# Masked-layer projections in three rounded passes, head-value products in one step, and a new step order

### What does this kernel compute?

```python
# layers 0, 1 (second half) and 2: a masked graph attention layer, one weight W (256x256) each
h = inp @ W                                   # "project"
e = leaky_relu(h @ a1 + (h @ a2).T)           # f1 and f2: two more columns of the same product
att = softmax(where(adj > 0, e, -big))        # 256x256 per sample
out = att @ h                                 # "mix"
# layer 1 begins with relu(x @ mlp1), an unmasked attention of width 512, relu(. @ mlp2) ("down")
# layer 3: four heads of width 64
s = (q @ k.T) * scale; att = softmax(where(adj, s, -inf)); out = (att @ v) @ Wo + bo
out = layernorm(out) * gamma + beta
```

### Which lines change?

The weights of the three masked projections are split into a high and a low part at the start, with their two extra columns. The steps `turn` 0 and 2 now also write a high and a low part of the normalised input (`norm_low` 0 and 2 are new VectorE steps), and `down` writes its output twice on ScalarE, with two new steps for the low part (`down_low`, one half on GpSimd, one on VectorE). `project` becomes three passes, and for layers 0 and 2 tile 1 goes first. `mix_heads` on TensorE becomes one step, after `turn_inv`. `norm` and `inv_t` move into other buffers. All values of `STARTS` are new, with 147 steps; in the new order the TensorE steps `scores` 0 and `scores` 1 stand next to each other.

```diff
 def turn_parts(i):
-    return [(PE, "turn", i), (ACT_E, "turn", i)] + [(DVE, "norm_low", i)] * (i in (1, 3))
+    return [(PE, "turn", i), (ACT_E, "turn", i), (DVE, "norm_low", i)]
...
-       (PE, "down", 0), (PE, "down", 1), (ACT_E, "down", 0), (ACT_E, "down", 1)]
+       (PE, "down", 0), (PE, "down", 1), (ACT_E, "down", 0), (POOL, "down_low", 0), (ACT_E, "down", 1), (DVE, "down_low", 0)]
...
-       (PE, "mix_heads", 0), (PE, "turn_inv", 0), (ACT_E, "turn_inv", 0), (PE, "mix_heads", 1), (DVE, "mix_heads", 0),
+       (PE, "turn_inv", 0), (ACT_E, "turn_inv", 0), (PE, "mix_heads", 0), (DVE, "mix_heads", 0),
...
+            def tile_order(g):
+                return (0, 1) if g == 1 else (1, 0)
...
             def down(f, s, n, before):
                 act.wait_ge(down_mm, nth(n, 2, 1 + f))
-                act.activation(low_t[s][:, f, :], banks[s][f][:, 0:NODES], ACT.Relu, bias=b_down[:, f:f + 1])\
-                    .then_inc(low_t_ready, 1)
+                for out in (low_t, down_high):
+                    act.activation(out[s][:, f, :], banks[s][f][:, 0:NODES], ACT.Relu, bias=b_down[:, f:f + 1])\
+                        .then_inc(low_t_ready, 1)
...
+            def down_low_(_, s, n, before):
+                dve.wait_ge(low_t_ready, nth(n, 4, 4))
+                dve.tensor_tensor(down_low[s][:, 1, :], low_t[s][:, 1, :], down_high[s][:, 1, :].bitcast(F32),
+                                  ALU.subtract).then_inc(down_low_second, 1)
...
             def project(g, s, n, before):
-                src = low_t[s] if g == 1 else norm_t[s]
+                parts = (down_high[s], down_low[s]) if g == 1 else (norm_high[s], norm_low[s])
...
-                for t in range(T):
-                    for k in range(KT):
...
-                        mm = pe.matmul(banks[s][t][:, 0:F + 2], src[:, k, tile(t)], w_gat[g][:, k, :],
-                                       start=(k == 0), stop=(k == KT - 1))
-                    mm.then_inc(h_mm[g], 1)
+                def highs(t):
+                    for k in range(KT):
...
+                        by_high(banks[s][t][:, 0:F + 2], [of_both(parts, ALL, k, tile(t))], [of_both(w_gat[g], ALL, k, ALL)],
+                                "lhs", first=(k == 0))
+
+                def lows(t):
+                    by_low(banks[s][t][:, 0:F + 2], [of_both(parts, ALL, k, tile(t)) for k in range(KT)],
+                           [of_both(w_gat[g], ALL, k, ALL) for k in range(KT)], "lhs").then_inc(h_mm[g], 1)
+
+                if g == 1:
+                    highs(0)
+                    highs(1)
+                    pe.wait_ge(down_low_first, n)
+                    pe.wait_ge(down_low_second, n)
+                    lows(0)
+                else:
+                    highs(1)
+                    pe.wait_ge(norm_low_ready[g], n)
+                    lows(1)
+                    highs(0)
+                lows(g == 1)
...
-            def mix_heads(i, s, n, before):
...
+            def mix_heads(_, s, n, before):
+                pe.wait_ge(head_t_ready[0], nth(n, 2, 2))
+                pe.wait_ge(head_t_ready[1], nth(n, 2, 2))
+                for i in range(HEADS // 2):
+                    for u in range(T):
+                        for r in range(2):
...
```

More of the change, by code:

```diff
@@ L133, in sems @@
             return [sem(f"{name}{i}") for i in range(n)]
-        w_gat = [sb(f"w_gat{g}", [P, KT, F + 2]) for g in range(3)]
         def parts_of(name, shape):
             return sb(name + "_high", shape, F32R), sb(name + "_low", shape, F32R)
+        w_gat = [parts_of(f"w_gat{g}", [P, KT, F + 2]) for g in range(3)]
+        gat_a = sb("gat_a", [P, 3, KT, 2])
         w_up = parts_of("w_up", [P, KT, H])
@@ L176, in bass_graph_layers @@
         y_out = lanes("y_out", [P, T, F])
-        norm = lanes("norm", [P, T, F])
         norm_t = lanes("norm_t", [P, KT, NODES])
@@ L208, in bass_graph_layers @@
         hid_low = over("hid_low", [P, HT, NODES], "probs", 2 * TILE)
+        down_high, down_low = over("down_high", [P, KT, NODES], "hid_t"), over("down_low", [P, KT, NODES], "hid_t", TILE)
         q_high, q_low = over("q_high", [P, KT, NODES], "hid_t"), over("q_low", [P, KT, NODES], "hid_t", TILE)
         k_high, k_low = over("k_high", [P, KT, NODES], "h_buf", TILE), over("k_low", [P, KT, NODES], "low_t")
-        inv_t, att_t = norm, low_t
+        norm = [b[:, HEADS - 1, :, :] for b in probs]
+        inv_t = [b[:, 0:KT, :] for b in hid_t]
+        att_t = low_t
         inv_wide = [b[:, :, :].rearrange("p k n -> p (k n)").rearrange("p (t h d) -> p t h d", t=T, h=HEADS)
@@ L218, in wide_of @@
             return buf[:, :, :, :].rearrange("p h t n -> p (h t n)")
+        stage_gat = [y_out[g][:, :, :] for g in range(3)]
         stage_full = wide_of(probs[3])[:, 0:HT * H].rearrange("p (k f) -> p k f", k=HT)
@@ L238, in bass_graph_layers @@
         turned, norm_t_ready = sems("turned", 4), sems("norm_t_ready", 4)
-        norm_low_ready = {1: sem("norm_low_ready1"), 3: sem("norm_low_ready3")}
+        norm_low_ready = sems("norm_low_ready", 4)
         h_mm, h_ready = sems("h_mm", 3), sems("h_ready", 3)
@@ L254, in bass_graph_layers @@
         full_mixed, full_exp, full_elu, full_sum = (sem(n) for n in ("full_mixed", "full_exp", "full_elu", "full_sum"))
-        down_mm, low_t_ready = sem("down_mm"), sem("low_t_ready")
+        down_mm, low_t_ready, down_low_first, down_low_second = (
+            sem(n) for n in ("down_mm", "low_t_ready", "down_low_first", "down_low_second"))
         qk_mm, qk_high_ready = sems("qk_mm", 2), sems("qk_high_ready", 2)
@@ L283, in bass_graph_layers @@
         WEIGHTS = {
-            "first": [(setup_adj, adj.rearrange("(p t) j -> p t j", t=T)), (w_gat[0][:, :, 0:F], rows(W0)),
+            "first": [(setup_adj, adj.rearrange("(p t) j -> p t j", t=T)), (stage_gat[0], rows(W0)),
                       halves_of(a0, 0)],
@@ L288, in bass_graph_layers @@
             "down": [(stage_down, rows(mlp2_w)), (b_down[:, :], column(mlp2_b))],
-            "gats": [(w_gat[1][:, :, 0:F], rows(W_hand)), halves_of(a_hand, 1), (w_gat[2][:, :, 0:F], rows(W2)),
+            "gats": [(stage_gat[1], rows(W_hand)), halves_of(a_hand, 1), (stage_gat[2], rows(W2)),
                      halves_of(a2, 2)],
@@ L302, in bass_graph_layers @@
         ALL3 = (slice(None),) * 3
-        SPLITS = {"up": [(w_up, ALL3, stage_up)], "full": [(w_full, (slice(None), slice(None), slice(2, H + 2)), stage_full)],
+        FIRST_F = (slice(None), slice(None), slice(0, F))
+        SPLITS = {"first": [(w_gat[0], FIRST_F, stage_gat[0])], "up": [(w_up, ALL3, stage_up)], "full": [(w_full, (slice(None), slice(None), slice(2, H + 2)), stage_full)],
                   "down": [(w_down, ALL3, stage_down)],
+                  "gats": [(w_gat[g], FIRST_F, stage_gat[g]) for g in (1, 2)],
                   "heads": [(w, ALL3, stage) for w, stage in zip((w_q, w_k, w_v), stage_qkv)]}
@@ L308, in bass_graph_layers @@
         CONSTANTS = 5
-        FOLDS = {"first": 2 * KT, "full": 2 * KT + 2 * HT + 2, "gats": 6 * KT + 2 * HT + 2}
+        FOLDS = {"first": 2 * KT + 2, "full": 2 * KT + 2 * HT + 4, "gats": 6 * KT + 2 * HT + 8}
+        def tile_order(g):
+            return (0, 1) if g == 1 else (1, 0)
         def run(engine, steps, setup):
@@ L394, in hid_low_ @@
                                    ALU.subtract).then_inc(hid_low_first[i], 1)
+            def down_low_(_, s, n, before):
+                pool.wait_ge(low_t_ready, nth(n, 4, 2))
+                pool.tensor_tensor(down_low[s][:, 0, :], low_t[s][:, 0, :], down_high[s][:, 0, :].bitcast(F32),
+                                   ALU.subtract).then_inc(down_low_first, 1)
             def beta_(_, s, n, before):
@@ L410, in out @@
                     .then_inc(y_ready, 1)
-            run(POOL, {"rstd": rstd_, "hid_low": hid_low_, "finish": finish, "finish_full": finish_full, "beta": beta_,
+            run(POOL, {"rstd": rstd_, "hid_low": hid_low_, "finish": finish, "finish_full": finish_full,
+                       "down_low": down_low_, "beta": beta_,
                        "out": out},
-                {("rstd", 1): remainders("up"), ("hid_low", 0): remainders("full"),
-                 ("finish_full", 0): remainders("down"), ("rstd", 2): remainders("heads")})
+                {("rstd", 0): remainders("first"), ("rstd", 1): remainders("up"), ("hid_low", 0): remainders("full"),
+                 ("finish_full", 0): remainders("down", "gats"), ("rstd", 2): remainders("heads")})
         @block.scalar
@@ L431, in turn @@
                 act.wait_ge(turned[l], n)
-                dst = norm_t[s] if l in (0, 2) else norm_high[s]
-                act.activation(wide(dst), banks[s][l == 1][:, :], ACT.Relu).then_inc(norm_t_ready[l], 1)
+                act.activation(wide(norm_high[s]), banks[s][l == 1][:, :], ACT.Relu).then_inc(norm_t_ready[l], 1)
             def up(half, s, n, before):
@@ L450, in project @@
             def project(i, s, n, before):
```

(62 more changed lines are left out.)

### What did one profiled run look like?

The page is one execution under the profiler, slowest core; times in us unless marked ns, Lnnn a source line. Parts: engine busy times, 40 slices in busy tenths (PEclk is TensorE's granted clock), DMA queues, the critical chain, the costliest instruction groups (busy, mean ns, idle before and its releaser), DMA issues.

```text
span 2919.3 us, 56959 instructions
## 1 busy us (share of the span) xinstructions
PE 2774.3 (95%) x20224; PEld 2484.4 (85%) x20224; DVE 2316.9 (79%) x8110; ACT 2267.7 (78%) x6023; POOL 966.1 (33%) x1231
## 2 busy tenths in 40 slices
PE   4899999999999999999999999999999999999996
PEld 4788888888888888888888888888888888888884
DVE  4778878878878878878778778788788788788774
ACT  3678778778787787787787787787787787787783
POOL 2233333333333333333333333333333333333322
PEclk9999999999999999999999999999999999999998
DMA  3000000000000000000000000000000000000000
GB/s 105 4 12 16 8 16 16 8 16 16 8 16 16 9 16 16 8 15 16 8 16 16 9 15 16 8 16 16 8 16 16 9 15 16 9 16 8 5 9 11
DMA packets 24587, 43.23 MB, mean 15 GB/s; under 512 B 3696, under 2 KB 6512, under 8 KB 24304
## 3 DMA queue, kind: packets, MB, share of 16 engines
q1 hardware_dynamic: 24304, 39.60, 4.4%
HBM read 22.81 MB, written 16.78 MB: 14 GB/s over the span
## 4 chain that ended last, share of the span: by engine, by line
PE 92%; DVE 6%; ACT 1%; issue 1%; POOL 0%; DMA 0%; POOLq 0%; SPq 0%; DVEq 0%
PE banks L790 15%; PE banks L797 14%; PE banks L803 14%; PE banks L798 13%; PE banks L842 12%; PE banks L815 11%; PE banks L1010 4%; PE banks L989 4%; DVE probs L742 3%; PE banks L854 2%; PE banks L1021 1%; PE banks L874 1%; DVE probs_t L564 1%; DVE norm L656 0%; ACT probs L525 0%
## 5 line engine op out<-in xcount | busy, mean ns | idle before, releaser
L375 POOL TENSOR_TENSOR var_eps<-mean_var,eps 128x2 f32<-128x2 f32 x256 | 55.6, 217 | 1025.3 <-DVE mean_var L645 1025.2
L790 PE MATMUL banks<-h_buf,probs_t 128*128 128x256 f32 x1536 | 377.7, 382 | 0.7 <-ACT probs_t L477 0.7
L815 PE MATMUL banks<-ident,probs 128*128 128x128 f32 x2048 | 307.2, 278 | 11.1 <-DVE probs L700 7.7
L790 PEld LDWEIGHTS banks<-h_buf,probs_t 128*128 128x128 f32 x1536 | 277.2, 193 | 30.0 <-ACT probs_t L477 1.4
L506 ACT ACTIVATE h_full_high<-banks 128x256 fp32r<-128x256 f32 x256 | 98.0, 383 | 253.6 <-PE banks L803 253.5
L797 PE MATMUL banks<-w_full_high,hid_high 128*128 128x258 f32 (+1 forms) x1024 | 282.2, 307 | 8.4 <-DVE w_full_low L584 7.8
L815 PEld LDWEIGHTS banks<-ident,probs 128*128 128x128 f32 x2048 | 234.3, 141 | 44.9 <-issue 15.6
L691 DVE SCALAR_TENSOR_TENSOR probs<-probs 128x256 f32<-128x256 f32 x512 | 262.4, 546 | 5.7 <-ACT probs L465 0.7
L387 POOL TENSOR_TENSOR x_cur<-x_cur,probs 128x256 f32<-128x256 f32 x128 | 91.3, 733 | 530.7 <-DVE probs L723 530.5
L471 ACT ACTIVATE probs<-probs,shift 128x256 f32<-128x256 f32 x512 | 256.6, 510 | 13.3 <-DVE probs L691 13.3
L798 PE MATMUL banks<-w_full_low,hid_high 128*128 128x258 f32 (+1 forms) x1024 | 258.2, 283 | 0.0
(11 more groups left out here) (151 smaller groups left out, 9269.6 us busy)
## 6 DMA issues: line engine op xcount, KB each, us to landing
x_in<-in_x_dram SPq DMA_DIRECT2D x64, 256.0 KB, 3.0
out_dram<-y_out SPq DMA_DIRECT2D x64, 256.0 KB, 3.2
probs_t<-in_L_gnn_mlp_w_dram SPq DMA_DIRECT2D x2, 512.0 KB, 7.5
probs<-in_L_gnn_W_fc_dram SPq DMA_DIRECT2D x1, 1024.0 KB, 8.8
w_gat<-in_L_gnn_W_dram SPq DMA_DIRECT2D x2, 256.0 KB, 5.3
probs_t<-in_L_gnn_a_dram SPq DMA_DIRECT2D x2, 256.0 KB, 6.9
hid_t<-in_L_gnn_a_fc_dram SPq DMA_DIRECT2D x1, 512.0 KB, 9.1
probs<-in_adj_dram SPq DMA_DIRECT2D x1, 256.0 KB, 3.3
```

The costliest lines, as they stand in the source:

```text
L790: mm = pe.matmul(out, a, b, start=(k == 0), stop=(k == len(lhs) - 1))
L815: tr = pe.transpose(bank[:, b * 2 * P + a * P:b * 2 * P + (a + 1) * P], src[:, a, b * P:(b + 1) * P], ident[:, :])
```

### How long did it take before?

| | before |
|---|---|
| time, median of 3 (lowest to highest) | 2919.81 us (2919.52 to 2920.84) |
| profiled execution, its time / its span | 2921.27 / 2919.3 us |
| TensorE (PE) busy | 2774.3 us, 95% |
| VectorE (DVE) busy | 2316.9 us, 79% |
| ScalarE (ACT) busy | 2267.7 us, 78% |
| GpSimd (POOL) busy | 966.1 us, 33% |
| chain that ended last, by engine | PE 92%, DVE 6%, ACT 1%, issue 1% |
| granted TensorE clock, mean | 0.991 of full speed |

### Did it help?

New time over old: 1.0163, so slower.

The changed kernel takes 2967.42 us (median of 4, 2964.91 to 2972.61), and the kernel before took 2920.32 us in the same comparison: a ratio of 1.0163, with a 95% interval of 1.0146 to 1.0181. It is slower by 47 us. The profiled execution took 2966.04 us, its span is 2964.2 us.

The account below looks back on a forecast made before the run. The prediction took TensorE to bound the kernel. From 2919.8 us it took off 75 us for the cheaper projections and added 35 us for the wait between the score steps, giving 2880 us, range 2840 to 2920 us.

Parts of the forecast that it names:

- What bounds the kernel: Whole kernel: TensorE bounds it, busy 95% of the span and 92% of the chain, so its savings per sample count.
- The other term: TensorE between the two score steps: the new order makes the wait 0.55 us longer per sample, 35 us in all.
- The wait between the score steps: TensorE, waiting for VectorE to reduce the first heads: the whole 1.7 us becomes a wait, 1.14 us before.
- The saving of the passes: Three projections on TensorE: about 4.25 us instead of 5.44, 1.2 us less per sample, 75 us over 64 samples.
- The added work on VectorE: Low parts: 88 us for the normalised input, some 25 for half of down_low; VectorE rises to about 85%, below TensorE.
- The way to the other side: VectorE's layer 2 low part between score reductions: TensorE waits over 1 us more per sample, near 2945 us; slower: chance 0.16.

### Why was the prediction wrong?

The prediction was 2880 us, within 2840 to 2920, and faster; measured are 2967 us, slower by 47.

**What bounds the kernel.** The prediction took TensorE as the bound, since it was busy 95% of the span and made up 92% of the chain, and so took 75 us off for the cheaper projections in full. This step failed, and it is nearly the whole error: with the new order and without the passes the kernel took 2961.9 us, with them 2967.4, so 75 us of gain became 5.5 us of loss. The other term, 35 us for the new order, came out at 41 us. One sample's period has two halves: in one TensorE never rests, and in the half around the attention scores it alternates with VectorE, which was busy there for 91% before the change and 98% after it. Neither the average of 79% before nor the 85% that was forecast shows it. TensorE's busy time did fall, by 37.9 us, but its idle time rose by 82.8 us.

**The main cause** of the slowdown is the new step order. With it, joined head-value products and float32 projections, the kernel took 2961.9 us, 41 of the 47 us. Within it, one step counts most: the changed kernel with the transposition of layer 2 put back between the two score steps took 2936.1 us, 31.3 us less. The remaining 15 us against the kernel before are start and end: the first scores start 9 us later, and the last three samples take 8 us more, while the steady period is as short as before (43.92 against 43.97 us).

**The wait between the score steps.** The prediction made it 1.7 us per sample with nothing left between them, 35 us more in all. It is 1.72 us, and the total rose by 37.0 us, so as a wait this term was right. That its 35 us came so near the 41 us of the whole order is partly luck. With the new order and float32 projections a period at full clock grew by 0.32 us only (44.29 against 43.97 us), some 20 us in all; about as much again comes from terms that the prediction did not have, a later start, a longer end and the granted clock. The clock fell in some periods only in the kernels with the standstill of 1.72 us. In the changed kernel this happened ten times in the steady stretch and cost about 1.0 us each time.

**The saving of the passes.** The prediction had 0.4 us per projection, 75 us in all, from twelve passes that take 1.41 us in the chain. In the timeline of the same trace these passes take 1.70 us from their first start to the step behind them (1509.22 to 1510.92 us), because the first pass starts while the matmuls ahead of it are still under way, and the chain counts that overlap with those matmuls. The projection of layer 2 measures 1.54 us instead of 1.75, or 0.29 us less with the transposition ahead of it, so 0.4 us was too large by about a quarter. What failed more is that little of it arrives. In the old order, with VectorE spared the new low parts (the third pass then reads the high part), two projections in passes brought 12 us, where the prediction's figure gives 44 and what they save at their own place, 0.6 us per sample, gives 38.

By the Trainium skill (FP8 and Floating Point Precision, section TensorE Precision Notes) a true float32 product takes four passes through the array; three would then be 1.31 us of the 1.75, as an estimate from that page. The trace shows less of a gain, 1.54 us, as the first pass behind a float32 transposition takes 0.21 us and the eleven others 0.12 each, where the estimate has 0.11.

**The added work on VectorE.** The prediction set it aside because VectorE stays below TensorE on average. In the old order the two low parts alone made the difference between 2964.7 and 2908.0 us, 56.8 us, where the work itself is 77 us at 0.60 us each. Both lay in the chain, that of layer 2 between the reductions of the two score steps. The whole change in the old order, with the steps put in by hand, took 2996.9 us. So the passes as they are made here, with their low parts on VectorE, gained nothing in either order that was run.

**The way to the other side** that the prediction named, VectorE's low part of layer 2 between the two reductions, is such a cost in the old order. In the changed kernel it is not the cause: without that low part it took 2965.6 us, the same within the runs. There it fills a place in which VectorE would wait for the second scores.

**Where the saving goes in the new order.** A period at full clock is 0.15 us shorter with the passes than without them (44.14 against 44.29 us), some 9 us in all. The first scores come 4.3 us later with them, and in the steady stretch of the profiled executions the clock falls ten times with them and three times without. TensorE's busy time falls from 2757.0 to 2736.4 us, but its idle time rises from 200.7 to 227.8 us, for ScalarE's copy of a projection (13.7 us) and VectorE's low parts (9.7 us) among others.

**What stays open.** Moving one of ScalarE's copies to end TensorE's wait for it made the kernel with the transposition back 62 us slower, as it delayed the row additions of layer 1, with which VectorE's full half begins. Whether some order makes the whole change faster than before was not tried further. Why the clock falls in some periods and not in others with the same wait is open too, and so is what the joined head-value products do by themselves.

### What carries over to other kernels?

Cut a period into stretches before an engine's saving is counted, and follow it to the end of the period: here 0.6 us per sample, saved where the steps stand, shortened the period by 0.2 us. A busy share does not price an added step either, not even that of a stretch: the low part of layer 2 lay in the chain in one order and filled a wait in the other. In a fixed order of steps, what stands between a product and the next one that waits for it is part of the design; one transposition there was worth 31 us, the clock included. When a change brings a new order with it, run the order alone first.

### What did the runs show of the hardware?

VectorE's shift step on 128x2 elements, between the reductions of the second scores, can last as long as an instruction of GpSimd beside it. In the changed kernel, the timeline of VectorE and then that of GpSimd (start us, us):

```profile
1536.48 0.17 DVE L775 TENSOR_SCALAR shift<-top 128x2 f32<-128x2 f32 x1
...
1538.84 1.30 DVE L775 TENSOR_SCALAR shift<-top 128x2 f32<-128x2 f32 x1
```

```profile
1538.83 1.28 POOL L403 TENSOR_TENSOR hid_low<-hid_t,hid_high 128x512 fp32r<-128x512 f32 x1 [3.00 <-ACT hid_high L462]
```

The same step took 0.17 us and 1.30 us; in the second case it ended within 0.03 us of GpSimd's low part of the hidden layer, which had started 0.01 us ahead of it. Over the run the 256 shift steps take 343 ns in the mean, at 0.17 us undisturbed some 44 us more on VectorE, in the half in which it has little to spare; in the kernel before the mean was 231 ns. By the Trainium skill (SBUF — State Buffer, section Who interferes with whom) VectorE and GpSimd share a pair of ports, and of two instructions that need it the later one waits for the whole of the first; a tensor_scalar can be such an instruction. The trace agrees, with 1.30 against 0.17 us.

The granted clock fell to half behind a standstill of TensorE of 1.72 us, in ten of some sixty periods with the same wait; in one of them it was 0.51 over the next 3.5 us.
